# Combine weights transposed by VectorE in 32x32 blocks and carried between partitions by on-chip DMAs

## The chip, the cores and the metric

The kernel runs on the eight cores of one Trainium2 chip. Each core works on two of the sixteen images and shares nothing with the others. The metric is the device time in microseconds of the slowest core. Before the change the median of three runs is 195.27 us (195.02 to 195.33). Each core has TensorE (PE, matrix products and transposes, its weight loads listed as PEld), VectorE (DVE), ScalarE (ACT), GpSimd (POOL) and SyncE (SP, which issues the DMAs).

## The reference, cut to what matters

A deformable attention layer with a residual comes first and is not touched. The change is in the soft mixture of experts behind it, for each image with 256 tokens, 8 experts of 128 slots and width 256:

```python
xn = rms_norm(x, gamma_x)                               # x: layer-normed tokens
se = rms_norm(slot_embeds, gamma_slot)
logits = jnp.einsum('bsd,etd->bset', xn, se)            # 256 tokens x 1024 slots
dispatch = jax.nn.softmax(logits, axis=1)               # over the tokens
slots = jnp.einsum('bsd,bset->betd', xn, dispatch)
h = jax.nn.gelu(slots @ w1, approximate=False)
processed = h @ w2
combine = jax.nn.softmax(logits.reshape(b, s, e * t), axis=-1)   # over the slots
out = jnp.einsum('bnd,bsn->bsd', processed.reshape(b, e * t, d), combine)
```

## The kernel before, in words

The program is written in Bass, one list of instructions for each engine, with semaphores between them. The order on every engine is the order in which the calls stand at the end of that engine's function; nothing reorders it.

Products of the second part are split: each fp32 operand becomes a high part (fp32r) and a low part (the rest), and TensorE computes high x high, high x low and low x high (split_product, line 1287). Making a pair takes two instructions: ScalarE or VectorE rounds (comb_high is `copy` at line 929, hidden_high is the cast at line 768), and VectorE or GpSimd subtracts (low_part at line 470 on VectorE, hidden_low at line 355 on GpSimd).

For image p (0 or 1) the steps are: logit(p,n), four products into PSUM, copied to `logits` in SBUF (tokens on partitions). logitT, exp over the tokens and dispatch make the dispatch weights `disp`. hidden_in(p,n) multiplies tokens and w1 (z). up(p,i), i = 0..15, computes slot tile s = i // 2, half i % 2 of the hidden layer; ScalarE applies GELU (hidden(p,i), line 1104), VectorE makes the high part, GpSimd the low part. comb_exp(p,t) is the exponential over the slots, in place in `logits`, for token tile t. The product with the combine weights needs slots on partitions, so combine(p,k), k = 0..3, transposes two experts x two token tiles of `logits` on TensorE (four 128x128 transposes, line 1519) into a PSUM bank; comb_high(p,k) and comb_low(p,k) split it into `comb`. gather(p,s), eight pieces of three products, accumulates hidden tile s times combine tile s in four banks; it waits for comb_low(p, s // 2), for the first low part of tile s at piece 0 and the second at piece 4. down(p,t) multiplies by w2 and finish(p,t) adds the residual.

The other four PSUM banks form a ring (RING_USES, line 129): each use takes the next bank and waits until the reader of the use four places earlier is done (take_bank). hidden(p,i) waits for the low part of hidden tile i-2 as well, since `h_f` has two buffers.

On SP the queue holds the loads at the start, the load of w2 (line 319) and the four stores of the result (line 322), which wait for finish.

## Time and profile before

| | before |
|---|---|
| median of three runs | 195.27 us |
| profiled execution, its own time | 195.21 us |
| its span, core 1 | 193.4 us |
| PE busy | 182.3 us, 94% |
| PEld busy | 148.4 us, 77% |
| VectorE busy | 93.5 us, 48% |
| ScalarE busy | 95.1 us, 49% |
| GpSimd busy | 72.3 us, 37% |
| DMA engines, hardware queue | 11.0% of 16 engines' span |

The span runs from the first to the last instruction of the slowest core; the run's own time is 1.8 us longer. Busy time is the share in which an engine executes, and a busy TensorE is not TensorE at its peak. The chain of work that ended last is followed back from the last instruction; on the page 82% of the span is PE's, 6% VectorE's, 3% DMA's and 3% ScalarE's. The DMA engines work in the first tenth of the span and when w2 is loaded, at about 54 to 61 us.

### The profile page before, as it was taken

The page shows a single profiled execution, that of the slowest core. Times are in us where ns is not written, and L with a number is a line of the kernel's source. Part 1 is how long each engine was busy: PE and PEld are TensorE (multiplying, and loading weights), DVE is VectorE, ACT ScalarE, POOL GpSimd, SP SyncE. Part 2 cuts the span into 40 slices and gives each one's busy share as a digit, 9 for nine tenths or more (in the row PEclk, how much of TensorE's full clock was granted, in tenths as well). Part 3 has the DMA queues.
Part 4 walks back from the last instruction along what each step waited for, and adds up shares of the span by engine and source line. Part 5 has one row for each costly group of instructions (what it writes and reads, how often), then busy time and mean ns, then how long its engine had stood idle before and what let it go on. Part 6 is the DMA issues. An engine that isn't in the chain of part 4 may idle for free.

```text
span 193.4 us, 3045 instructions; the slowest of 8 cores (192.3 to 193.4 us)
## 1 busy us (share of the span) xinstructions
PE 182.3 (94%) x1147; PEld 148.4 (77%) x1147; DVE 93.5 (48%) x198; ACT 95.1 (49%) x184; POOL 72.3 (37%) x72
## 2 busy tenths in 40 slices
PE   6798899997789899999999999999999999999994
PEld 5566363551468688998988989898989998998993
DVE  1558764479338954494464376245611512321351
ACT  3179966787525987274023739837310331312330
POOL 2222859803630016545273004231410852462500
PEclk9999999999999999999999999999999999999999
DMA  5698100000053000000000000000010000000001
GB/s 124 176 300 255 42 0 2 2 3 0 0 127 93 0 0 0 2 3 0 0 0 3 2 2 0 3 0 0 0 31 0 27 0 3 0 0 3 0 0 54
DMA packets 4350, 6.08 MB, mean 31 GB/s; under 512 B 496, under 2 KB 3696, under 8 KB 4336
## 3 DMA queue, kind: packets, MB, share of 16 engines
q1 hardware_dynamic: 4336, 5.89, 11.0%
q8 instruction: 9, 0.15, 0.3%
q14 instruction: 5, 0.04, 0.1%
HBM read 5.37 MB, written 0.52 MB: 30 GB/s over the span
## 4 chain that ended last, share of the span: by engine, by line
PE 82%; DVE 6%; issue 3%; DMA 3%; ACT 3%; SPq 0%; ACTq 0%
PE bank L1287 38%; PE banks L1287 27%; DMA small_operands<-small 3%; PE banks L1414 2%; PE bank L1519 2%; PE bank L1510 2%; PE bank L1428 2%; PE bank L1500 2%; PE bank L1298 1%; PE bank L1350 1%; DVE slot_embT_lo L791 1%; PE banks L1398 1%; DVE h L615 1%; PE banks L1313 1%; PE bank L1437 1%
## 5 line engine op out<-in xcount | busy, mean ns | idle before, releaser
L355 POOL TENSOR_TENSOR hidden_lo<-h_f,hidden_hi 128x512 fp32r<-128x512 f32 x32 | 43.4, 1359 | 80.8 <-DVE hidden_hi L768 80.8
L1104 ACT ACTIVATE h_f<-bank,col_rec 128x512 f32<-128x512 f32 x32 | 21.8, 688 | 32.4 <-PE bank L1287 25.3
L1287 PE MATMUL banks<-comb_hi,hidden_hi 128*128 128x256 f32 x128 | 36.6, 286 | 0.0
L1287 PE MATMUL banks<-comb_lo,hidden_hi 128*128 128x256 f32 x128 | 36.2, 283 | 0.0
L1287 PE MATMUL banks<-comb_hi,hidden_lo 128*128 128x256 f32 x128 | 36.2, 283 | 0.0
L768 DVE CAST hidden_hi<-h_f 128x512 fp32r<-128x512 f32 x32 | 17.3, 540 | 35.2 <-ACT h_f L1104 19.4
L1287 PE MATMUL bank<-z_hi,disp_hi 128*128 128x512 f32 x64 | 26.1, 407 | 0.5 <-issue 0.5
L1287 PE MATMUL bank<-z_lo,disp_hi 128*128 128x512 f32 x64 | 25.2, 393 | 0.0
L1287 PE MATMUL bank<-z_hi,disp_lo 128*128 128x512 f32 x64 | 25.1, 393 | 0.0
L1287 PEld LDWEIGHTS banks<-comb_hi,hidden_lo 128*128 128x128 f32 x128 | 24.5, 191 | 0.3
L1287 PEld LDWEIGHTS banks<-comb_hi,hidden_hi 128*128 128x128 f32 x128 | 24.5, 191 | 0.3
L1287 PEld LDWEIGHTS banks<-comb_lo,hidden_hi 128*128 128x128 f32 x128 | 24.5, 191 | 0.0
L1287 PEld LDWEIGHTS bank<-z_hi,disp_hi 128*128 128x128 f32 x64 | 12.1, 188 | 3.0 <-issue 0.9
L1298 PE MATMUL bank<-blank 128*128 128x512 f32 x39 | 12.9, 462 | 1.5 <-POOL blank L412 1.5
L1287 PEld LDWEIGHTS bank<-z_lo,disp_hi 128*128 128x128 f32 x64 | 12.0, 188 | 2.8
L1287 PEld LDWEIGHTS bank<-z_hi,disp_lo 128*128 128x128 f32 x64 | 12.1, 189 | 2.1
L929 ACT ACTIVATE comb_hi<-bank 128x512 fp32r<-128x512 f32 x8 | 4.7, 595 | 15.7 <-PE bank L1519 15.7
L1298 PEld LDWEIGHTS bank<-blank 128*128 128x128 f32 x39 | 8.2, 220 | 4.7 <-issue 1.6
L1414 PE MATMUL banks<-h,small_operands 64*64 64x512 f32 x64 | 8.7, 615 | 1.0 <-DVE h L615 1.0
L1065 ACT ACTIVATE dispT<-bank,col_neg 128x256 f32<-128x256 f32 x16 | 7.4, 475 | 4.1 <-DVE col_neg L716 4.1
L1287 PE MATMUL bank<-w_hi,slot_embT_hi 128*128 128x256 f32 x32 | 9.1, 285 | 0.0
L1005 ACT ACTIVATE h<-banks,small_operands 128x1024 f32<-128x1024 f32 x7 | 7.8, 1115 | 2.6 <-PE banks L1398 2.6
(181 smaller groups left out, 345.0 us busy)
## 6 DMA issues: line engine op xcount, KB each, us to landing
w_in<-w SPq DMA_DIRECT2D x2, 1024.0 KB, 11.0
logits<-slot_embeds SPq DMA_DIRECT2D x1, 1024.0 KB, 14.2
small_operands<-small SPq DMA_DIRECT2D x1, 539.5 KB, 7.7
small_operands<-small SPq DMA_DIRECT2D x1, 521.5 KB, 9.1
xs<-x SPq DMA_DIRECT2D x2, 256.0 KB, 3.5
out<-xs SPq DMA_DIRECT2D x4, 128.0 KB, 1.9
small_operands<-small SPq DMA_DIRECT2D x1, 385.0 KB, 14.7
small_operands<-small SPq DMA_DIRECT2D x1, 212.5 KB, 6.4
```

Source lines behind the costliest of these rows:

```text
L355: pool.tensor_tensor(lo, h_f[:, i % 2], hi.bitcast(F32), ALU.subtract).then_inc(g.h_lo_ready, 1)
L768: dve.tensor_copy(h_p[s % 2][0][:, fh * BANK:(fh + 1) * BANK], h_f[:, i % 2]).then_inc(g.h_hi_ready, 1)
L929: return act.activation(dst, src, ACT.Copy, **kw)
L1005: act.activation(h1[:, d % 2], ps_pre, ACT.Relu, bias=col("cpb_b1")).then_inc(g.h1_ready, 1)
L1065: act.activation(dispT[:, slot], ring_bank("logitT", p, k)[:, e * TOK:(e + 1) * TOK], ACT.Exp, bias=col_neg[:, slot:slot + 1], accum_out=c ...
L1104: act.activation(h_f[:, i % 2], ring_bank("up", p, i)[:], ACT.Gelu, scale=col_rec[:, p, i // 2:i // 2 + 1])\
L1287: last = pe.matmul(ps, stationary[u], moving[v], start=first and i == 0 and j == 0, stop=final and i == len(steps) - 1 and j == len(TERMS) ...
L1298: pe.matmul((ring[RING_BANKS - 1] if bank is None else bank)[:], blank[:, 0:P], blank[:], start=True, stop=True)
L1414: last = pe.matmul(ps_h2[cols_out, tile(r, BANK)], w2[rows, rows], h1[rows, d % 2, tile(j, BANK)], start=True, stop=True)
L1428: last = pe.matmul(ps[pair * BLOCK:(pair + 1) * BLOCK], w3_pair[:], h2[d % H2_BUFS][:, tile(j, BANK)], start=True, stop=True)
L1500: last = pe.transpose(ps[:, e * TOK + t * P:e * TOK + (t + 1) * P], logits[:, t, tile(2 * k + e)], ident)
L1510: last = pe.transpose(ps[:, tile(e)], dispT[:, 4 * half + e, tile(t)], ident)
```

## The change

All combine() calls but combine(0,0) are gone from TensorE. In their place VectorE transposes `logits` in blocks of 32x32 (comb_blocks, one call for each token tile): within each group of 32 partitions, row a of a block becomes partition a. The blocks go to a new buffer `blocks`, sorted by the group of partitions that they belong on. SP then issues 16 DMAs from `blocks` to `turned`, both in SBUF, one for each pair of source group i and target group j, each with 32 partitions and one run in each: 1,536 bytes for image 0 (experts 2 to 7) and 2,048 bytes for image 1 (all eight). That is 48 KB and 64 KB a DMA. comb_high and comb_low of these experts read `turned` in place of a PSUM bank; comb_high waits for all 16 DMAs of the image. The uses of the ring for the removed calls are gone too, the copies of the next image's logits wait for the blocks in place of the transposes, and k_bd and v_bd are allocated ahead of the other early tiles.

```diff
--- before.py
+++ after.py
@@ -130,17 +130,14 @@
-    + _of(0, "up", 6) + _of(0, "comb", 1, 2) + _of(0, "up", 7, 8) + _of(1, "xnT", 0) + _of(0, "up", 9)
+    + _of(1, "proj", 0) + _of(0, "up", 6, 7, 8) + _of(1, "xnT", 0) + _of(0, "up", 9, 10) + _of(1, "logit", 0)
...
@@ -208,6 +205,8 @@
             def at(name, shape, dt=F32):
                 return sb(name, shape, dt, early_scope)
+            k_bd = at("k_bd", [P, PJG])
+            v_bd = at("v_bd", [P, IMAGES, P])
             stats, mv = at("stats", [P, TT, 6]), at("mv", [P, TT, 2])
             vv, rstd = at("vv", [P, TT]), at("rstd", [P, TT])
             xn_tok = at("xn_tok", [P, TT, DIM])
@@ -218,8 +217,6 @@
             th_g, vg_m2 = at("th_g", [P, PJ]), at("vg_m2", [P, PJ])
             w_samp = at("w_samp", [P, TT, 2 * KG])
             kv_m = at("kv_m", [P, HALVES, PJ, GROUPS])
-            k_bd = at("k_bd", [P, PJG])
-            v_bd = at("v_bd", [P, IMAGES, P])
             pos_in = at("pos_in", [P, COORDS, PJ, WIN], F32R)
             cpb_w1 = at("cpb_w1", [P, PAIRS * P], F32R)
             h1 = at("h1", [P, 2, DUO * CHUNK])
@@ -231,6 +228,7 @@
             attn = at("attn", [P, TT, PATCHES, KEYS, GROUPS])
         z1_p = parts("z1", [P, TILES, FF])
         z_p = z0_p, z1_p
+        blocks, turned = (sb(n, [P, TILES * ETS]) for n in ("blocks", "turned"))
         h2 = [h2_two[:, 0], h2_two[:, 1], xn_tok[:].rearrange("p t d -> p (t d)")]
@@ -244,6 +242,14 @@
+
+
+        SQUARE, SQUARES = 32, P // 32
+        by_source, by_target = (b[:].rearrange("p (q e t s) -> p q e t s", q=SQUARES, e=ET_TILES, t=TILES) for b in (blocks, turned))
+
+        def turned_parts(p):
+
+            return 2 if p == 0 else 0
@@ -266,7 +272,7 @@
             p_centred_ready p_xn_ready p_xnT_ready p_xnT_hi_ready p_xnT_lo_ready logits_ps_ready logits0_ready logits1_ready
             half_max_ready row_max_ready row_neg_ready logitsT_ready col_max_ready col_neg_ready dispT_ready col_rec_ready
             comb_exp_ready row_rec_ready disp_ps_ready disp_hi_ready disp_lo_ready z_ps_ready z_hi_ready z_lo_ready
-            combT_ready comb_hi_ready comb_lo_ready up_ready gelu_ready h_hi_ready h_lo_ready g_ps_ready g_bank_ready g_hi_ready
+            combT_ready blocks_ready turned_got comb_hi_ready comb_lo_ready up_ready gelu_ready h_hi_ready h_lo_ready g_ps_ready g_bank_ready g_hi_ready
             g_lo_ready out_ready y_ready stored"""
         g = type("Signals", (), {n: sem(n) for n in names.split()})
@@ -286,6 +292,12 @@
                     "logitT": (g.dispT_ready, ET_TILES * p + 2 * i + 2), "disp": (g.disp_lo_ready, 4 * p + i + 1),
                     "z": (g.z_lo_ready, 4 * p + i + 1), "comb": (g.comb_lo_ready, 4 * p + i + 1),
                     "up": (g.gelu_ready, 2 * ET_TILES * p + i + 1), "out": (g.y_ready, TILES * p + i + 1)}[step]
+
+        TURNS = (("comb", 0), ("comb", 1))
+
+        def turn(step, p):
+
+            return TURNS.index((step, p))
         taken = []
@@ -317,6 +329,15 @@
                 sp.wait_ge(g.w1_split, HALVES * FF_BANKS)
                 sp.dma_start(w2_in, w2.rearrange("(f p) d -> p f d", p=P)).then_inc(g.w2_got, 16)
+                for u, (step, p) in enumerate(TURNS):
+                    sp.wait_ge(g.blocks_ready, TILES * (u + 1))
+                    if u:
+                        sp.wait_ge(g.comb_lo_ready, 4 * p)
+                    some = slice(turned_parts(p), ET_TILES)
+                    for i in range(SQUARES):
+                        for j in range(SQUARES):
+                            sp.dma_start(by_target[j * SQUARE:(j + 1) * SQUARE, i, some], by_source[i * SQUARE:(i + 1) * SQUARE, j, some])\
+                                .then_inc(g.turned_got, 16)
                 for n in range(TT):
                     sp.wait_ge(g.y_ready, n + 1)
                     sp.dma_start(out[n // TILES, n % TILES], xs[:, n]).then_inc(g.stored, 16)
@@ -701,7 +722,8 @@
                     if p == 0:
                         dve.wait_ge(g.seT_ready, 4)
-                    wait(dve, g.combT_ready, 4 * p)
+                    wait(dve, g.combT_ready, p)
+                    wait(dve, g.blocks_ready, TILES * p)
                     dve.tensor_copy(logits[:, 1, half * BANK:(half + 1) * BANK], ring_bank("logit", p, 2 * half + 1)[:])\
                         .then_inc(g.logits1_ready, 1)
@@ -733,6 +755,16 @@
                         wait(dve, g.comb_exp_ready, TILES * p)
                         dve.tensor_scalar(row_neg[:], row_max[:], -1.0, None, ALU.mult).then_inc(g.row_neg_ready, 1)
+                def comb_blocks(p, t):
+
+                    u = turn("comb", p)
+                    dve.wait_ge(g.comb_exp_ready, TILES * p + t + 1)
+                    wait(dve, g.turned_got, 16 * SQUARES * SQUARES * u)
+                    first = turned_parts(p)
+                    dve.transpose(by_source[:, :, first:, t].rearrange("p j e a -> p e j a"),
+                                  logits[:, t, first * P:].rearrange("p (e j a) -> p e j a", j=SQUARES, a=SQUARE))\
+                        .then_inc(g.blocks_ready, 1)
+
                 def row_reciprocals(p):
                     dve.wait_ge(g.comb_exp_ready, TILES * p + TILES)
                     dve.reciprocal(row_rec[:, p], row_sum[:, p]).then_inc(g.row_rec_ready, 1)
@@ -751,8 +783,12 @@
                 def comb_low(p, k):
                     dve.wait_ge(g.comb_hi_ready, 4 * p + k + 1)
-                    hi, lo = (comb_p[j][:, 2 * k:2 * k + 2].rearrange("p e n -> p (e n)") for j in range(2))
-                    low_part(lo, ring_bank("comb", p, k)[:], hi).then_inc(g.comb_lo_ready, 1)
+                    if 2 * k < turned_parts(p):
+                        hi, lo = (comb_p[j][:, 2 * k:2 * k + 2].rearrange("p e n -> p (e n)") for j in range(2))
+                        low_part(lo, ring_bank("comb", p, k)[:], hi).then_inc(g.comb_lo_ready, 1)
+                    else:
+                        hi, lo = (comb_p[j][:, 2 * k:2 * k + 2].rearrange("p e (t i b) -> p i (e t) b", t=TILES, b=SQUARE) for j in range(2))
+                        low_part(lo, by_target[:, :, 2 * k:2 * k + 2].rearrange("p i e t b -> p i (e t) b"), hi).then_inc(g.comb_lo_ready, 1)
                 def hidden_high(p, i):
@@ -846,6 +882,8 @@
                 hidden_high(0, 1)
                 hidden_high(0, 2)
                 comb_low(0, 0)
+                comb_blocks(0, 0)
+                comb_blocks(0, 1)
                 col_reciprocals(0, 1)
                 disp_low(0, 2)
                 hidden_high(0, 3)
@@ -881,6 +919,8 @@
                 row_reciprocals(0)
                 z_low(1, 2)
                 hidden_high(0, 14)
+                comb_blocks(1, 0)
+                comb_blocks(1, 1)
                 disp_low(1, 0)
                 col_reciprocals(1, 0)
                 disp_low(1, 1)
@@ -1049,7 +1089,8 @@
                         act.wait_ge(g.seT_ready, 4)
-                    wait(act, g.combT_ready, 4 * p)
+                    wait(act, g.combT_ready, p)
+                    wait(act, g.blocks_ready, TILES * p)
                     copy(logits[:, 0, half * BANK:(half + 1) * BANK], ring_bank("logit", p, 2 * half)[:])\
                         .then_inc(g.logits0_ready, 1)
@@ -1087,12 +1128,16 @@
                     copy(z_p[p][0][:, t, fh * BANK:(fh + 1) * BANK], z_bank(p, n)[:]).then_inc(g.z_hi_ready, 1)
                 def comb_high(p, k):
-                    act.wait_ge(g.combT_ready, 4 * p + k + 1)
-
                     if p:
                         act.wait_ge(g.g_bank_ready, 4 * p)
-                    copy(comb_p[0][:, 2 * k:2 * k + 2].rearrange("p e n -> p (e n)"), ring_bank("comb", p, k)[:])\
-                        .then_inc(g.comb_hi_ready, 1)
+                    if 2 * k < turned_parts(p):
+                        act.wait_ge(g.combT_ready, p + k + 1)
+                        copy(comb_p[0][:, 2 * k:2 * k + 2].rearrange("p e n -> p (e n)"), ring_bank("comb", p, k)[:])\
+                            .then_inc(g.comb_hi_ready, 1)
+                    else:
+                        act.wait_ge(g.turned_got, 16 * SQUARES * SQUARES * (turn("comb", p) + 1))
+                        copy(comb_p[0][:, 2 * k:2 * k + 2].rearrange("p e (t i b) -> p i (e t) b", t=TILES, b=SQUARE),
+                             by_target[:, :, 2 * k:2 * k + 2].rearrange("p i e t b -> p i (e t) b")).then_inc(g.comb_hi_ready, 1)
                 def hidden(p, i):
@@ -1655,14 +1700,11 @@
                 dispatch(0, 3)
                 projection(1)
                 up(0, 6)
-                combine(0, 1)
-                combine(0, 2)
                 gather(0, 1, *every_piece)
                 up(0, 7)
                 up(0, 8)
                 prep_channels(1)
                 up(0, 9)
-                combine(0, 3)
                 gather(0, 2, *every_piece)
                 gather(0, 3, *every_piece)
                 up(0, 10)
@@ -1695,22 +1737,18 @@
                 up(1, 1)
                 up(1, 2)
                 up(1, 3)
-                combine(1, 0)
                 down(0, 0)
                 up(1, 4)
                 up(1, 5)
                 gather(1, 0, *every_piece)
                 down(0, 1)
-                combine(1, 1)
                 up(1, 6)
                 gather(1, 1, *every_piece)
                 up(1, 7)
-                combine(1, 2)
                 up(1, 8)
                 gather(1, 2, *every_piece)
                 up(1, 9)
                 up(1, 10)
-                combine(1, 3)
                 up(1, 11)
                 gather(1, 3, *every_piece)
                 up(1, 12)
```

On TensorE, around combine(0,1) and combine(0,2). Before, the transposes of `logits` stand between up(0,6) (products of z and disp) and gather(0,1):

```order
L1287 MATMUL bank<-z_hi,disp_hi 128x512
L1287 MATMUL bank<-z_hi,disp_lo 128x512
L1287 MATMUL bank<-z_lo,disp_hi 128x512
L1519 MATMUL bank<-small_operands,logits 128x128 x8
L1287 MATMUL banks<-comb_hi,hidden_hi 128x256
L1287 MATMUL banks<-comb_hi,hidden_lo 128x256
L1287 MATMUL banks<-comb_lo,hidden_hi 128x256
```

and now:

```order
L1332 MATMUL bank<-z_lo,disp_hi 128x512
L1332 MATMUL bank<-z_hi,disp_hi 128x512
L1332 MATMUL bank<-z_hi,disp_lo 128x512
L1332 MATMUL bank<-z_lo,disp_hi 128x512
L1332 MATMUL banks<-comb_hi,hidden_hi 128x256
L1332 MATMUL banks<-comb_hi,hidden_lo 128x256
L1332 MATMUL banks<-comb_lo,hidden_hi 128x256
```

The row of eight transposes is gone, and gather(0,1) follows up(0,6) directly. The same holds at five more places, with four transposes each.

On VectorE, around hidden_high(0,0) to hidden_high(0,4); hidden_hi is hidden_high, disp_lo is disp_low. Before:

```order
L721 RECIPROCAL col_rec<-col_sum 128x4
L768 CAST hidden_hi<-h_f 128x512 x3
L470 TENSOR_TENSOR comb_lo<-bank,comb_hi 128x512
L721 RECIPROCAL col_rec<-col_sum 128x4
L470 TENSOR_TENSOR disp_lo<-bank,disp_hi 128x512
L768 CAST hidden_hi<-h_f 128x512 x2
L470 TENSOR_TENSOR disp_lo<-bank,disp_hi 128x512
```

and now:

```order
L743 RECIPROCAL col_rec<-col_sum 128x4
L804 CAST hidden_hi<-h_f 128x512 x3
L491 TENSOR_TENSOR comb_lo<-bank,comb_hi 128x512
L764 STREAM_TRANSPOSE blocks<-logits 128x6x4x32 x2
L743 RECIPROCAL col_rec<-col_sum 128x4
L491 TENSOR_TENSOR disp_lo<-bank,disp_hi 128x512
L804 CAST hidden_hi<-h_f 128x512 x2
L491 TENSOR_TENSOR disp_lo<-bank,disp_hi 128x512
```

Two block transposes have come between comb_low(0,0) and the reciprocals, ahead of disp_low(0,2) and hidden_high(0,3).

On VectorE again, at hidden_high(0,14) and (0,15). Before:

```order
L470 TENSOR_TENSOR z_lo<-bank,z_hi 128x512
L768 CAST hidden_hi<-h_f 128x512
L470 TENSOR_TENSOR disp_lo<-bank,disp_hi 128x512
L721 RECIPROCAL col_rec<-col_sum 128x4
L470 TENSOR_TENSOR disp_lo<-bank,disp_hi 128x512
L470 TENSOR_TENSOR z_lo<-bank,z_hi 128x512
L768 CAST hidden_hi<-h_f 128x512
```

and now:

```order
L491 TENSOR_TENSOR z_lo<-bank,z_hi 128x512
L804 CAST hidden_hi<-h_f 128x512
L764 STREAM_TRANSPOSE blocks<-logits 128x8x4x32 x2
L491 TENSOR_TENSOR disp_lo<-bank,disp_hi 128x512
L743 RECIPROCAL col_rec<-col_sum 128x4
L491 TENSOR_TENSOR disp_lo<-bank,disp_hi 128x512
L491 TENSOR_TENSOR z_lo<-bank,z_hi 128x512
L804 CAST hidden_hi<-h_f 128x512
```

Two larger block transposes, those of image 1, stand ahead of disp_low(1,0), disp_low(1,1), z_low(1,3) and hidden_high(0,15). On SP the 32 DMAs stand between the load of w2 and the stores. On ScalarE the order is as before.

## Rows read from the trace of the kernel before

**Rows 1.** Both dies: us from first to last instruction, mean granted TensorE clock.
```profile
die 0 (median of its cores): 192.9 us, clock 1.000
die 1 (median of its cores): 193.1 us, clock 1.000
```

**Rows 2.** Window on core 1: busy us and instructions (x) of each engine.
```profile
core 1: us, PE busy (x) PEld busy (x) DVE busy (x) ACT busy (x) POOL busy (x), PEclk, DMA share, GB/s
67.30:190.60 123.30, 123.20 (x804) 111.71 (x804) 51.99 (x102) 51.32 (x92) 44.30 (x33) 1.00 0.01 4
```

**Rows 3.** Chain of waits: start us, us, what.
```profile
82.94 0.87 PE bank L1519 x8
...
91.25 0.44 PE bank L1519 x4
...
162.97 0.44 PE bank L1519 x4
```

**Rows 4.** Groups by shape, VectorE: count, busy us, mean ns of one.
```profile
L727 DVE TENSOR_REDUCE half_max<-logits 128x2 f32<-128x1024 f32 x4 | 4.9, 1215 | 0.1
...
L470 DVE TENSOR_TENSOR w_lo<-w_in,w_hi 128x2048 fp32r<-128x2048 f32 x1 | 2.3, 2277 | 0.0
```

**Rows 5.** VectorE's timeline: start us, us, instruction, [idle before and releaser].
```profile
76.59 0.17 DVE L721 RECIPROCAL col_rec<-col_sum 128x4 f32<-128x4 f32 x1
...
78.25 0.42 DVE L768 CAST hidden_hi<-h_f 128x512 fp32r<-128x512 f32 x1
```

**Rows 6.** ScalarE's timeline around the second and third combine copies.
```profile
81.22 0.69 ACT L1104 ACTIVATE h_f<-bank,col_rec 128x512 f32<-128x512 f32 x1
83.41 1.09 ACT L929 ACTIVATE comb_hi<-bank 128x512 fp32r<-128x512 f32 x2 [1.50 <-PE bank L1519]
84.39 1.92 ACT L929 ACTIVATE w_hi<-w_in 128x2048 fp32r<-128x2048 f32 x1
86.19 0.69 ACT L1104 ACTIVATE h_f<-bank,col_rec 128x512 f32<-128x512 f32 x1
```

**Rows 7.** Timeline of SP's queue, DMA issues.
```profile
4.10 0.43 SPq L314 DMA_DIRECT2D logits<-slot_embeds  x1
4.57 2.60 SPq L315 DMA_DIRECT2D small_operands<-small  x1
53.90 0.38 SPq L319 DMA_DIRECT2D w_in<-w  x1
```

**Rows 8.** DMA issues: count, KB each, median us to landing.
```profile
xs<-x SPq DMA_DIRECT2D x2, 256.0 KB, 3.5
out<-xs SPq DMA_DIRECT2D x4, 128.0 KB, 1.9
```

**Rows 9.** Chain of waits, where up(0,9) begins.
```profile
89.86 1.39 PE bank L1287 x6
```

**Rows 10.** VectorE, then GpSimd, then the chain (gather(0,6), (0,7)).
```profile
125.50 0.69 DVE L470 TENSOR_TENSOR disp_lo<-bank,disp_hi 128x512 fp32r<-128x512 f32 x1 [0.82 <-ACT disp_hi L929]
...
127.37 0.42 DVE L768 CAST hidden_hi<-h_f 128x512 fp32r<-128x512 f32 x1
...
124.76 1.28 POOL L355 TENSOR_TENSOR hidden_lo<-h_f,hidden_hi 128x512 fp32r<-128x512 f32 x1 [3.63 <-DVE hidden_hi L768]
127.86 1.29 POOL L355 TENSOR_TENSOR hidden_lo<-h_f,hidden_hi 128x512 fp32r<-128x512 f32 x1 [1.81 <-DVE hidden_hi L768]
...
125.70 5.75 PE banks L1287 x48
```

**Rows 11.** ScalarE at the second image's first combine copy.
```profile
137.96 0.60 ACT L929 ACTIVATE comb_hi<-bank 128x512 fp32r<-128x512 f32 x1 [2.49 <-PE bank L1519]
```

**Rows 12.** VectorE's split of w2 and GpSimd beside it.
```profile
96.66 2.28 DVE L470 TENSOR_TENSOR w_lo<-w_in,w_hi 128x2048 fp32r<-128x2048 f32 x1
...
96.82 3.27 POOL L355 TENSOR_TENSOR hidden_lo<-h_f,hidden_hi 128x512 fp32r<-128x512 f32 x1 [0.36 <-DVE hidden_hi L768]
```

**Rows 13.** ScalarE behind down(0,1).
```profile
151.79 0.69 ACT L1104 ACTIVATE h_f<-bank,col_rec 128x512 f32<-128x512 f32 x1 [1.36 <-POOL hidden_lo L355]
```

More of the change, by code:

```diff
@@ L132 @@
     + _of(0, "pv", 0) + _of(0, "seT", 2) + _of(0, "proj", 0) + _of(0, "seT", 3) + _of(0, "last", 2) + _of(0, "lastT", 2)
-    + _of(0, "xnT", 0) + _of(0, "last", 3) + _of(0, "logit", 0)
-    + _of(0, "logit", 1) + _of(0, "lastT", 3) + _of(0, "logit", 2) + _of(0, "logitT", 0, 1) + _of(0, "logit", 3)
-    + _of(0, "logitT", 2, 3) + _of(0, "disp", 0, 1) + _of(0, "up", 0, 1, 2) + _of(1, "pv", 0) + _of(0, "up", 3)
-    + _of(0, "comb", 0) + _of(0, "disp", 2) + _of(0, "up", 4, 5) + _of(0, "disp", 3) + _of(1, "proj", 0)
-    + _of(0, "up", 6) + _of(0, "comb", 1, 2) + _of(0, "up", 7, 8) + _of(1, "xnT", 0) + _of(0, "up", 9)
-    + _of(0, "comb", 3) + _of(0, "up", 10) + _of(1, "logit", 0) + _of(0, "up", 11) + _of(1, "logit", 1)
-    + _of(0, "up", 12, 13) + _of(1, "logit", 2, 3) + _of(1, "logitT", 0, 1, 2) + _of(1, "z", 0, 1)
-    + _of(1, "logitT", 3) + _of(0, "up", 14, 15) + _of(1, "z", 2, 3) + _of(1, "disp", 0, 1, 2, 3)
-    + _of(1, "up", 0, 1, 2, 3) + _of(1, "comb", 0) + _of(0, "out", 0) + _of(1, "up", 4, 5) + _of(0, "out", 1)
-    + _of(1, "comb", 1) + _of(1, "up", 6, 7) + _of(1, "comb", 2) + _of(1, "up", 8, 9, 10) + _of(1, "comb", 3)
-    + _of(1, "up", 11, 12, 13, 14, 15) + _of(1, "out", 0, 1))
+    + _of(0, "xnT", 0) + _of(0, "last", 3) + _of(0, "logit", 0, 1) + _of(0, "lastT", 3) + _of(0, "logit", 2)
+    + _of(0, "logitT", 0, 1) + _of(0, "logit", 3) + _of(0, "logitT", 2, 3) + _of(0, "disp", 0, 1) + _of(0, "up", 0, 1, 2)
+    + _of(1, "pv", 0) + _of(0, "up", 3) + _of(0, "comb", 0) + _of(0, "disp", 2) + _of(0, "up", 4, 5) + _of(0, "disp", 3)
+    + _of(1, "proj", 0) + _of(0, "up", 6, 7, 8) + _of(1, "xnT", 0) + _of(0, "up", 9, 10) + _of(1, "logit", 0)
+    + _of(0, "up", 11) + _of(1, "logit", 1) + _of(0, "up", 12, 13) + _of(1, "logit", 2, 3) + _of(1, "logitT", 0, 1, 2)
+    + _of(1, "z", 0, 1) + _of(1, "logitT", 3) + _of(0, "up", 14, 15) + _of(1, "z", 2, 3) + _of(1, "disp", 0, 1, 2, 3)
+    + _of(1, "up", 0, 1, 2, 3) + _of(0, "out", 0) + _of(1, "up", 4, 5) + _of(0, "out", 1)
+    + _of(1, "up", 6, 7, 8, 9, 10, 11, 12, 13, 14, 15) + _of(1, "out", 0, 1))
 RING_BANKS = 4
```

## The prediction

> **What bounds the kernel.** I read the cores and dies first: both dies at full granted clock with medians of 192.9 and 193.1 us, beside the 193.4 us of core 1, the longest, so no die is special [rows 1]. The profiled execution took 195.21 us, 1.8 us more than its span, and stands 0.06 us under the median of 195.27 of the three runs; I work from 195.21 and carry the 0.06 over at the end. The windows come next: from 67.3 us to 190.6 us TensorE is busy 123.2 of 123.3 us, while VectorE and ScalarE have 52 us each [rows 2]. So in this stretch anything taken off TensorE shortens the kernel, as long as nobody makes TensorE wait instead. The chain of waits says the same: it stays on TensorE there, and the transposes of the combine weights stand in it as pieces of their own [rows 3]. A removed transpose is therefore a full gain, and the question is what the new route makes TensorE wait for.
>
> **What goes.** Seven of the eight combine() calls, four transposes of 128x128 each. They sit in the chain as one piece of 0.87 us (two calls), and as five of 0.44 us, from 91.25 to 162.97 us [rows 3]: 0.87 + 5 x 0.44 = 3.07 us. The ring of four PSUM banks is used seven times less; the uses that come closer together wait for GELU outputs or sums that are finished long before, so I cost that at nothing. comb_high and comb_low stay, but read SBUF. ScalarE copies 128x2048 from SBUF in 1.92 us, so 128x512 in some 0.6 us, where two from PSUM took 1.09 [rows 6]: I allow 0.08 us for the pair.
>
> **What comes, first image (stall A).** VectorE gets two 32x32 block transposes of 128x768 behind comb_low(0,0), which lets the next instruction begin at 76.59 us [rows 5]. The trace has no such instruction. Nearest are one-input and two-input passes from SBUF at one element per cycle: 128x1024 in 1.215 us, 128x2048 in 2.277 us, which is 1.04 ns an element and 0.15 us fixed [rows 4]; 128x768 is 0.95 us. Lower bound: the rate of the cast, 128x512 in 0.42 us [rows 5], gives 0.56 us. Upper bound: the same pass held up by a GpSimd instruction, 1.29 us more once. I take 0.95, so the blocks are done at 78.45 us. What they push back on VectorE is hidden_high(0,3), from 78.25 to about 79.1 us; GpSimd's low part then ends at 80.9 instead of 80.0 us, and ScalarE's next GELU began at 81.22 anyway [rows 5, 6]: covered.
>
> Then SP issues 16 copies of 48 KB. Its queue is idle there. In the burst at the start an issue takes 0.43 us with 0.04 before the next, a single one later 0.38 [rows 7]. I take 0.43 from start to start. Bounds: 0.38 and 0.48; the 2.60 us of the ninth [rows 7] is behind several MB still in flight, and here each engine has two packets a copy. From issue to landing the quickest kind took 1.9 us, the loads of x 3.5 us [rows 8]; I take 1.9, with 1.5 as an estimate for a copy of half the bytes and 3.5 as the upper end. The last one has landed at 78.5 + 15 x 0.43 + 1.9 = 86.85 us.
>
> Who waits: ScalarE, in order. comb_high(0,1) stands right behind the GELU that ends at 81.91 us, and now waits for all 16 copies, where it waited for TensorE until 83.41. Queued behind it are comb_high(0,2), the split of w2 (1.92 us) and hidden(0,6). Before, the start of comb_high to the end of hidden(0,6) took 86.88 - 83.41 = 3.47 us [rows 6]; with the two SBUF reads 3.55. So hidden(0,6) ends at 90.4 us. Its output frees the bank that up(0,9) takes (four ring uses earlier it was up(0,6)). Without the 0.87 us TensorE reaches up(0,9) at 89.86 - 0.87 = 88.99 us [rows 9]. Stall A = 90.4 - 88.99 = 1.4 us. gather(0,2), next, needs comb_low(0,1) only, done 0.7 us after the cast behind hidden(0,6), inside the 1.39 us of up(0,9). By the bounds A is 0 (blocks in 0.56, 0.38 an issue, 1.5 to land: 84.95, hidden(0,6) at 88.5) to 3.8 us (0.48 an issue, 3.5 to land: 89.2).
>
> The Trainium skill ("DMA: Bandwidth & Descriptors", Rules for kernel authors) warns that transfers under 64 KB are mostly overhead and asks to coalesce them, and in Anatomy of one DMA gives about 2.0 us fixed for each; with 2.0 in place of 1.9 the stall would be 1.5 us. The trace agrees on the size (1.9 us) but also shows that issues go out 0.47 us apart while earlier ones are in flight [rows 7].
>
> **Second image (stall B).** Two transposes of 128x1024, 1.21 us each at the same rate, stand behind hidden_high(0,14), so from 124.6 to 126.95 us. Before, the next instruction, a dispatch low part, began at 125.50 [rows 10]. Everything behind moves by 1.45 us: hidden_high(0,15) from 127.37 to 128.8, GpSimd's low part of it from 127.86-129.15 to 129.3-130.6 us. gather(0,7) needs that at its fifth piece: gather(0,6) and (0,7) run 5.75 us from 125.70 [rows 10], so the fifth piece of the second is at 125.70 + 0.75 x 5.75 = 130.0. The cover was 0.85 us; stall B = 1.45 - 0.85 = 0.6 us. Bounds: 0 (0.69 us each) to 1.9 us, if the transposes also wait for the 1.28 us of GpSimd that start at 124.76. The copies, 64 KB each, land at 127.0 + 15 x 0.43 + 1.9 = 135.4; ScalarE is free for comb_high(1,0) at 135.47, where it waited for TensorE until 137.96 [rows 11]. Hidden, and in the worst case 2.5 us may be lost there before TensorE sees any.
>
> **Port.** The low parts of the combine weights now have both inputs in SBUF. The one of w2 has too, and while it ran 2.28 us from 96.66 GpSimd's low part took 3.27 instead of 1.29 us, ending 1.15 us after it [rows 12]. So seven times GpSimd may be 0.7 us late. The tightest place is gather(1,1), which now follows down(0,1) by one up() of 1.39 us instead of up() plus combine(): its fifth piece comes 2.83 us after down(0,1) ends at 149.35, and the low part it needs is done about 2.4 us after (ScalarE, waiting for it, goes on at 151.79) [rows 13]. No comb_low stands between; 0.4 us of cover remains, and I cost the port at nothing.
>
> **Sum.** -3.07 + 1.4 + 0.6 = -1.07 us: 195.21 - 1.07 = 194.14; with the 0.06, and rounding, 194.1 to 194.2. I say 194.1 us.
>
> **Rivals.**
> 1. *Copies in time.* Two-port rate for the transposes and issues at 0.38 us: A and B vanish, the whole 3.07 us is gained, 192.1 us; 192.7 with B alone. For it: the mid-kernel issue of 0.38 us. Against: ScalarE asks for the data 3.4 us after the blocks are ready, and 16 issues alone take longer than that; only slack behind it helps. Chance 0.17.
> 2. *Copies late, slower.* ScalarE's in-order wait for the first batch passes the gain. With B at 0.6 the break-even is A = 2.47 us, last landing at 87.9 us, 1.1 us later than I have it: 0.50 us an issue with 1.9 to land, or 0.43 with 3.0. Landing like the loads of x (3.5 us) at 0.48 an issue gives A = 3.8 us: 196.5 us. Blocks twice as dear per element add 1.9 us to A and 2.4 to B on top. Chance 0.21, without the part within 0.2%.
> 3. *The lock.* The transposes wait for GpSimd, as GpSimd waited for the w2 split [rows 12]: B = 1.9, 195.4 us, no change. Against: no one-input pass at full element rate overlaps GpSimd in the trace, so this is open. Chance 0.12. The Trainium skill ("SBUF — State Buffer", Who interferes with whom) keeps that lock to two-port modes and two SBUF inputs; by it a one-element-per-cycle transpose would not take it, and B stays 0.6.
>
> **How the numbers follow.** The forecast, both stalls of a part of the gain, has 0.50, with its own range 193.3 to 194.9 us. 195.27 +- 0.2% (what a measurement here can tell from no change) is 194.9 to 195.7. Faster: rival 1 and nearly all of the forecast, 0.65. Same: rival 3 and the near side of rival 2, 0.14. Slower: 0.21. The range, from rival 1 to most of rival 2: 192.3 to 196.2 us.
>
> **What would show it.** Right: ScalarE idle about 5 us before the first comb_hi from turned, released by DMA; TensorE idle once before up(0,9), 1 to 2 us, and once inside gather(0,7), about half a us; four PE pieces of 128x128 fewer in each gap, TensorE else gapless. SP's 16 rows at 0.43 us from start to start, landing 1.9 us; STREAM_TRANSPOSE rows of 0.95 and 1.21 us. Wrong: issues above 0.5 us or landing above 3 us (slower), transposes stretched beside GpSimd (rival 3), or new idle time of TensorE after 143 us, which I cost at nothing.

## The result: slower, 200.8 us

| | before | after |
|---|---|---|
| median, same chip | 195.16 us (195.02 to 195.33) | 200.78 us (200.75 to 200.89) |
| ratio | | 1.029 (95%: 1.027 to 1.031) |
| span of the profiled execution | 193.4 us | 199.0 us |
| VectorE busy | 93.5 us | 100.2 us |
| DMA, hardware queue | 11.0% | 13.9% |

The forecast was 194.1 us, 192.3 to 196.2. The time lies outside, on the other side. All eight cores are alike: spans of 198.1 to 199.0 us at a mean granted clock of 0.981 to 0.983, where it was 1.0 before. I read core 2. Some executions are several per cent longer, with the cores of one die at a lower granted clock; every time in this document is the median of the others, and of experiment 8, which had no others, one undisturbed core is read. First the chain of waits of the changed kernel (start us, us, what), from SP's copies of image 0 to gather(0,2):

```profile
80.89 0.59 SPq L339
...
82.79 1.57 SPq L339
...
88.20 0.59 SPq L339
88.83 1.91 DMA turned<-blocks
...
91.29 0.61 ACT comb_hi L969
91.91 1.80 ACT w_hi L969
93.70 0.58 ACT h_f L1149
94.29 0.04 issue
94.33 2.93 PE bank L1332 x6
97.26 6.90 PE banks L1332 x48
```

Before, this stretch of the chain was TensorE's alone. Now it runs through fifteen issues one by one, the landing of the sixteenth (its 1.91 us are counted from the start of its issue at 88.83), and ScalarE's queue. Two things are new in the last two rows as well: up(0,9), six products, takes 2.93 us where [rows 9] has 1.39, and gather(0,2) 6.90 us where a gather of 48 products has 5.75 [rows 10]. The windows of the changed kernel on core 2 say why (PE busy us and PEclk, the granted clock, are what to read):

```profile
core 2: us, PE busy (x) PEld busy (x) DVE busy (x) ACT busy (x) POOL busy (x), PEclk, DMA share, GB/s
80.00:88.80 8.80, 8.80 (x56) 7.76 (x54) 5.78 (x13) 1.18 (x2) 4.10 (x4) 1.00 0.28 70
88.80:94.30 5.50, 0.10 (x1) 0.00 (x0) 0.00 (x0) 3.54 (x5) 0.00 (x0) 0.88 0.11 27
94.30:97.30 3.00, 2.97 (x8) 2.40 (x9) 2.99 (x4) 1.73 (x3) 1.66 (x1) 0.50 0.00 0
97.30:100.70 3.40, 3.40 (x21) 3.40 (x21) 0.06 (x1) 0.69 (x1) 1.29 (x1) 0.64 0.00 0
100.70:104.00 3.30, 3.30 (x30) 3.30 (x29) 2.61 (x4) 0.00 (x0) 1.75 (x2) 1.00 0.00 0
```

TensorE stands still from 88.7 to 94.3 us. Its granted clock falls to 0.50, half of 2.4 GHz, inside that stretch (hence the 0.88 of the second window) and stays there until about 99.7 us, 5.4 us into the work behind it (hence the 0.64 of the fourth). So the idle stretch is paid for a second time: 2.93 - 1.39 + 6.90 - 5.75 = 2.69 us.

The second stall, from the same chain further on:

```profile
131.01 0.42 DVE hidden_hi L804
131.43 2.28 DVE blocks L764 x2
133.71 0.57 DVE disp_lo L491
...
135.54 0.35 DVE hidden_hi L804
135.89 0.07 issue
135.96 1.29 POOL hidden_lo L376
137.24 0.04 issue
137.29 1.70 PE banks L1332 x12
```

gather(0,6) and (0,7) take 138.99 - 132.45 = 6.54 us instead of 5.75: 0.79 us lost. After 139 us TensorE has no gap, and the four transposes of image 1 are a full gain. The sixteen copies of image 1 are not hidden from ScalarE, though: its first split of them begins at 145.22 us after 2.22 us of waiting, where the prediction had them in time and 2.5 us as the most that could be lost there before TensorE sees any. By that figure, with another 0.3 us image 1 would have had a stall of its own.

The sum of the profiled execution: -3.07 (transposes gone) + 5.59 (idle, 88.74 to 94.33) + 2.69 (clock) + 0.79 - 0.08 (an earlier start of this stretch) = 5.9 us; the chains end at 191.06 and 196.84 us, 5.8 apart, and the last store lands in 1.7 instead of 1.9 us: 5.6 us, as the medians say.

### The profile page after: what moved, and what is told of

Read it like the earlier page. It is cut to its first block, busy times and chain, and to the rows that moved or that the text cites. A ratio compares the mean times of both kernels' runs of the same rounds, so it can differ in the third digit from the quotient of the medians.

```text
span 199.0 us, 3021 instructions; the slowest of 8 cores (198.1 to 199.0 us)
## 1 busy us (share of the span) xinstructions
PE 183.3 (92%) x1119; PEld 148.8 (75%) x1119; DVE 100.2 (50%) x202; ACT 95.1 (48%) x184; POOL 74.1 (37%) x72
## 3 DMA queue, kind: packets, MB, share of 16 engines
q1 hardware_dynamic: 5872, 7.73, 13.9%
## 4 chain that ended last, share of the span: by engine, by line
PE 71%; DVE 10%; ACT 6%; SPq 5%; issue 4%; POOL 2%; DMA 1%; ACTq 0%; POOLq 0%
PE bank L1332 33%; PE banks L1332 22%; SPq L339 5%; PE bank L1343 5%; PE banks L1459 2%; DVE blocks L764 2%; PE bank L1473 2%; PE bank L1545 2%; ACT h_f L1149 1%; POOL hidden_lo L376 1%; PE bank L1395 1%; DVE slot_embT_lo L827 1%; DMA turned<-blocks 1%; DVE h L636 1%; ACT w_hi L969 1%
## 5 line engine op out<-in xcount | busy, mean ns | idle before, releaser
L376 POOL TENSOR_TENSOR hidden_lo<-h_f,hidden_hi 128x512 fp32r<-128x512 f32 x32 | 45.3, 1416 | 85.0 <-DVE hidden_hi L804 85.0
L804 DVE CAST hidden_hi<-h_f 128x512 fp32r<-128x512 f32 x32 | 19.2, 602 | 37.8 <-ACT h_f L1149 24.1
L1332 PE MATMUL banks<-comb_hi,hidden_hi 128*128 128x256 f32 x128 | 37.1, 290 | 0.5 <-POOL hidden_lo L376 0.5
L1332 PEld LDWEIGHTS banks<-comb_hi,hidden_hi 128*128 128x128 f32 x128 | 25.2, 197 | 1.2 <-POOL hidden_lo L376 0.7
L1332 PEld LDWEIGHTS banks<-comb_hi,hidden_lo 128*128 128x128 f32 x128 | 25.1, 196 | 0.5
L1332 PEld LDWEIGHTS banks<-comb_lo,hidden_hi 128*128 128x128 f32 x128 | 25.1, 196 | 0.0
L1343 PE MATMUL bank<-blank 128*128 128x512 f32 x39 | 14.0, 499 | 1.5 <-POOL blank L433 1.5
L1343 PEld LDWEIGHTS bank<-blank 128*128 128x128 f32 x39 | 9.1, 243 | 4.9 <-issue 1.6
L969 ACT ACTIVATE comb_hi<-turned 128x512 fp32r<-128x512 f32 x7 | 4.2, 622 | 11.2 <-DMA turned<-blocks 11.2
L1332 PE MATMUL bank<-w_hi,slot_embT_lo 128*128 128x256 f32 x32 | 9.1, 283 | 0.0
```

Of the source, the lines that this page charges most:

```text
L376: pool.tensor_tensor(lo, h_f[:, i % 2], hi.bitcast(F32), ALU.subtract).then_inc(g.h_lo_ready, 1)
L804: dve.tensor_copy(h_p[s % 2][0][:, fh * BANK:(fh + 1) * BANK], h_f[:, i % 2]).then_inc(g.h_hi_ready, 1)
L969: return act.activation(dst, src, ACT.Copy, **kw)
L1332: last = pe.matmul(ps, stationary[u], moving[v], start=first and i == 0 and j == 0, stop=final and i == len(steps) - 1 and j == len(TERMS) ...
L1343: pe.matmul((ring[RING_BANKS - 1] if bank is None else bank)[:], blank[:, 0:P], blank[:], start=True, stop=True)
```

## The experiments

The kernel before took 194.99 to 195.12 us on the chips of these runs. "Before" in a ratio is its time beside the experiment.

### 1. Is the clock a cost of its own?

```diff
                 prep_channels(1)
+                for _ in range(24):
+                    pe.matmul(ps_g[0], blank[:, 0:P], blank[:], start=False, stop=False)
                 up(0, 9)
```

> The kernel after, with 24 products of zeros (128x128 by 128x512, added to an open accumulation bank, so that nothing changes in it) on TensorE just ahead of up(0,9), where it stands idle for 5.6 us. Theory (the idle stretch costs twice: 5.6 us itself and then 2.7 us at the lower granted clock): the zeros take 24 x 0.23 = 5.5 us inside the stretch, the clock stays at 1.0 and the 2.7 us go: 200.8 - 2.7 = 198.1 us. Rival (up(0,9) and gather(0,2) are slow because of operands or port traffic, not of the idle time): the slow stretch stays, 200.8 us or more.

Measured: 198.84 us (198.13 to 199.16), ratio 1.017 (1.014 to 1.021). The chain of this run:

```profile
89.72 5.49 PE banks L1708 x24
95.22 1.52 PE bank L1332 x6
```

On this core TensorE reaches the stall 1.0 us later than in the changed kernel (89.72 for 88.74), and the products of zeros end at 95.21 us, 0.2 us after the GELU for which TensorE would have waited. Yet the kernel is 1.9 us faster: up(0,9) takes 1.52 us, the 48 products behind it 5.75, and the clock is 1.00 on all cores. The lower clock is a term of its own. The time is still 0.7 us above the expected 198.1.

### 2. The splits of the carried weights behind two GELUs

```diff
-                comb_high(0, 1)
-                comb_high(0, 2)
                 w2_high()
                 hidden(0, 6)
                 hidden(0, 7)
                 prep_normT(1)
+                comb_high(0, 1)
+                comb_high(0, 2)
                 hidden(0, 8)
```

> The kernel after, with comb_high(0,1) and comb_high(0,2) moved on ScalarE from ahead of the split of w2 to behind prep_normT(1): same DMAs at the same times. Theory (TensorE stands because hidden(0,6) is queued behind copies that wait for DMAs): up(0,9) starts on time at 88.9 us, then gather(0,2) waits for its combine weights, landed at 90.8 plus 0.62 and 0.69 us, about 1.9 us of idle time and no lower clock: 200.8 - 5.6 - 2.7 + 1.9 = 194.4 us. Rival (the data are simply late for gather(0,2), whatever the order): the idle time only moves, 199 us or more.

Measured: 196.26 us (196.01 to 197.0), ratio 1.006 (1.004 to 1.008): 4.5 us faster than the changed kernel, but 1.9 above the expectation. Four of the cores, and then windows of core 2:

```profile
core 1: 192.2 us, clock 1.000
core 2: 194.3 us, clock 0.991
core 4: 192.7 us, clock 1.000
core 5: 194.3 us, clock 0.991
```

```profile
89.90:92.10 2.20, 0.10 (x2) 0.05 (x1) 0.85 (x2) 1.52 (x3) 0.00 (x0) 0.97 0.09 22
92.10:94.50 2.40, 2.40 (x11) 2.40 (x12) 0.78 (x2) 0.43 (x2) 1.28 (x1) 0.50 0.00 0
```

Six cores have 191.6 to 192.7 us at full clock; cores 2 and 5 have 194.3. Core 2 idles 2.1 us ahead of gather(0,2) and core 5 idles 1.9, and on both a clock of 0.50 follows, which stretches that gather by about 1.5 us. On core 1 with 1.9 us at the same place, core 6 with 2.1 and core 4 with 2.3, none follows. So near 2 us the length of the idle stretch alone does not decide; what does is open. The kernel's time is that of the slowest core, so two such cores of eight are enough for it to count in full.

### 3 and 4. Each image alone

One image by the new route, the other by TensorE as before. The core of the edit for image 1 alone, with image 0's ring uses and waits put back too:

```diff
-            return 2 if p == 0 else 0
+            return ET_TILES if p == 0 else 0
...
-                comb_blocks(0, 0)
-                comb_blocks(0, 1)
...
                 up(0, 6)
+                combine(0, 1)
+                combine(0, 2)
...
                 up(0, 9)
+                combine(0, 3)
```

Image 0 alone is the mirror of it: comb_blocks(1, 0) and (1, 1) out, the four combine(1, k) back.

> Image 0 as in the kernel before (transposes on TensorE), image 1 by blocks and DMAs. Theory: four transposes less, 4 x 0.44 = 1.76 us, against the 0.8 us that gather(0,7) waits because the block transposes of image 1 stand ahead of hidden_high(0,15): 195.2 - 1.8 + 0.8 = 194.2 us. Rival (the DMA route costs in image 1 too, by late combine weights or port conflicts): 195.2 us or more.

> Image 0 (but for the first pair) by blocks and DMAs, image 1 as in the kernel before. Theory: 3 x 0.44 = 1.3 us gained, 5.6 us of idle time and 2.7 us of low clock lost: 195.2 + 7.0 = 202.2 us. Rival (loss spread over both images): about 198 us.

Measured: image 1 alone 194.08 us, ratio 0.995 (0.994 to 0.996), so about -0.95 = -4 x 0.44 + 0.8; image 0 alone 201.92 us, ratio 1.034 (1.031 to 1.037). Both are as expected. The whole loss belongs to image 0, and the small gain of image 1 already has its stall in it.

### 5 and 6. The blocks earlier

```diff
                 col_reciprocals(0, 0)
+                comb_blocks(0, 0)
+                comb_blocks(0, 1)
                 hidden_high(0, 0)
...
                 comb_low(0, 0)
-                comb_blocks(0, 0)
-                comb_blocks(0, 1)
...
                 row_reciprocals(0)
+                comb_blocks(1, 0)
+                comb_blocks(1, 1)
                 z_low(1, 2)
                 hidden_high(0, 14)
-                comb_blocks(1, 0)
-                comb_blocks(1, 1)
```

> Change: the block transposes of image 0 stand ahead of hidden_high(0,0), some 6 us earlier on VectorE, those of image 1 behind row_reciprocals(0), ahead of z_low(1,2); nothing else moves, ScalarE's order is as in the changed kernel. Theory (the 12.4 us of the first batch of issues and copies, then ScalarE's in-order wait, make the idle stretch and the lower clock behind it): the first blocks are done at about 72.3 us, the last copy has landed 12.4 us later, at 84.7, hidden(0,6) ends at 84.7 + 3.55 = 88.2 us, before TensorE reaches up(0,9) at 88.9; stall, clock loss and the stall in gather(0,7) vanish: 195.1 - 3.07 = 192.0 to 192.4 us. Rival (the transfers or the transposes cost TensorE elsewhere, as by late low parts of gather(0,0)): more idle time of TensorE before 80 us, 194 us or more.

Measured: 192.61 us, ratio 0.988 (0.986 to 0.990), 8 us faster than the changed kernel from the order of four instructions. No clock term, no stall before up(0,9) or in gather(0,7). It is 0.2 us above the upper end of the expectation. The full gain on this chip would be 194.99 - 3.07 = 191.9 us; of the 0.7 us left over it, 0.6 is one wait of TensorE (us in total, times, longest):

```profile
PE bank L1555 <- ACT h_f L1149: 0.6, 1, 0.6
```

Both transposes stand ahead of hidden_high(0,0), which begins at 72.07 us instead of 71.28; GpSimd's low part and the next GELU follow late.

Experiment 6 adds the order of experiment 2.

> Change: as the run before, and on ScalarE the second and third combine copies also stand behind prep_normT(1), as in the second experiment. Theory: with 3 us more slack for the copies no core shows idle time of TensorE of 1.9 us, so no lower clock: 192.0 to 192.4 us, like the run before; if the run before still idles by some tenths of a us on single cores, this one is the faster of the two. Rival (the order on ScalarE makes gather(0,2) late whatever the copies do): idle time before gather(0,2) remains and the time is 194 to 196 us, as in the second experiment.

Measured: 193.56 us, ratio 0.993 (0.992 to 0.995). A miss: it is 0.95 us slower than 5. TensorE waits another 0.6 us ahead of gather(0,2), for comb_low(0,1), and that gather takes 6.00 us for 5.75. comb_high(0,1) now stands behind a copy that needs a TensorE transpose ending at 89.7 us, so the split is late although the data have been there for 6 us. The rival's mechanism holds, at a smaller price.

### 7. Two queues issue

```diff
-                    for i in range(SQUARES):
+                    for i in range(SQUARES if u else 2):
...
                 disp_high(0, 2)
+                act.wait_ge(g.blocks_ready, TILES)
+                for i in range(2, SQUARES):
+                    for j in range(SQUARES):
+                        act.dma_start(...).then_inc(g.turned_got, 16)
                 disp_high(0, 3)
```

> Change: of the 16 copies of image 0 eight are issued by SP and eight by ScalarE behind disp_high(0,2), which then has its issues in the way of disp_high(0,3) and hidden(0,5). Theory (an issue costs its own queue 0.63 us, engine by engine): each queue needs 8 x 0.63 = 5 us and one long issue perhaps 1.6 us, both done by about 84.5 us, the last landed at about 86.4 instead of 90.7; ScalarE's GELU of up(0,5) is 5 us later, so up(0,8) waits some 2 to 3 us for its bank, but not for the copies: 194 to 198 us, and issue rows of 0.59 us on both queues. Rival (issues share one generator of descriptors): rows of about 1.2 us on both queues while both issue, the last landed at 90 us or later, time 200 us or more.

Measured: 195.68 us, ratio 1.004 (1.003 to 1.006). The issues of image 0 on both queues (min/median/max ns, first and last start):

```profile
L339 SPq DMA_DIRECT2D turned<-blocks x8: 572/592/2317, 77.8 to 84.0; - x8
L1259 ACTq DMA_DIRECT2D turned<-blocks x8: 580/630/2004, 77.8 to 84.0; - x8
```

Side by side, an issue costs 0.59 and 0.63 us, not 1.2: each queue pays its own, and the rival of a shared generator falls. The data are there at 86.2 instead of 90.7 us. Time is lost where ScalarE's issues stand ahead of disp_high(0,3): on core 2 TensorE waits 1.7 us for xn_f and 0.9 for a GELU (0.2 to 0.9 on the cores). The Trainium skill ("DMA: Bandwidth & Descriptors", Issuing engines are not separate DMA queues) says that issuing from several engines saves only the time that a sequencer takes to issue, usually little. The rows agree with the mechanism; here that time was the large one.

### 8. What sets the time of an issue

```diff
+                    if u == 0:
+                        group([(spare_at(n % 6, ...), blank[0:32, 0:384].bitcast(F32)) for n in range(12)])
+                        group([(spare_at(n), blank[:, 0:384].bitcast(F32)) for n in range(6)])
+                        group([(spare_at(n, slice(32, 64)), small[0:32, ...]) for n in range(6)])
...
```

group issues the copies that it is given and waits for them; spare is read by nobody, small lies in device memory.

> Added to the changed kernel on SP, behind the 16 copies of image 0: six groups of DMAs into a buffer that nobody reads, each group waited for before the next begins: 12 from SBUF of 32 partitions x 1536 bytes, then 6 of each kind: SBUF 128 partitions x 1536 bytes, device memory 32 rows x 1536 bytes, SBUF 32 partitions x 64 bytes, SBUF 16 partitions x 1536 bytes, device memory 128 rows x 1536 bytes. Theory (an issue costs by the number of pieces and not by bytes, and more for SBUF sources than for device memory): 0.59 us for 32 partitions of either width, below 0.5 us for 32 rows of device memory, more than 0.8 us for 128 partitions, less than 0.5 us for 16. Rival (the queue is full and paces the issues by the transfers): 64 byte pieces issue in 0.4 us or less, and the first six of a group go out faster than the later ones.

Measured: 210.2 us for the whole kernel, which is not compared, as the probe adds its own copies. The rows are of core 0, whose clock of 0.983 is that of the changed kernel. The groups in their order, min/median/max ns of an issue:

```profile
L348 SPq DMA_DIRECT2D spare<-blank x12: 590/590/592, 89.3 to 96.2; - x12
...
L348 SPq DMA_DIRECT2D spare<-blank x6: 523/609/611, 98.2 to 101.4; - x6
...
L348 SPq DMA_DIRECT2D spare<-small x6: 352/421/423, 103.7 to 106.0; - x6
...
L348 SPq DMA_DIRECT2D spare<-blank x6: 562/590/593, 108.5 to 111.7; - x6
...
L348 SPq DMA_DIRECT2D spare<-blank x6: 507/590/598, 114.7 to 117.8; - x6
...
L348 SPq DMA_DIRECT2D spare<-small x6: 357/432/614, 119.7 to 122.2; - x6
```

32 partitions of 1,536 bytes, 128 of them, 32 of 64 bytes and 16 of 1,536 bytes all take 0.59 to 0.61 us from SBUF to SBUF; from device memory 32 rows take 0.42 and 128 rows 0.43. Neither theory is right: not the number of pieces, and not the transfers. What goes with the price is the two ends. The stores of the result, from SBUF to device memory, agree with that (changed kernel):

```profile
L343 SPq DMA_DIRECT2D out<-xs x4: 332/345/366, 148.4 to 196.9; - x4
```

So 0.34 to 0.43 us with device memory at one end, 0.59 with SBUF at both.

### 9. A version that beats both

The blocks of image 0 on both sides of hidden_high(0,0), in VectorE's idle time; those of image 1 as in experiment 5:

```diff
                 col_reciprocals(0, 0)
+                comb_blocks(0, 0)
                 hidden_high(0, 0)
+                comb_blocks(0, 1)
                 hidden_high(0, 1)
```

> Change: as in the fifth experiment, but the two block transposes of image 0 stand on VectorE at both sides of hidden_high(0,0) (where VectorE idled 0.75 and 1.25 us before), not both ahead of it. Theory: hidden_high(0,0) begins at 71.3 us as in the kernel before, not at 72.1, so the idle 0.6 us of TensorE ahead of dispatch(0,2) is gone; the blocks are done at 72.6 instead of 72.1 us, the copies have landed at about 83.9, hidden(0,6) ends at about 87.5, still before TensorE reaches up(0,9) at 88.3: 192.71 - 0.6 = 192.1 us, the whole 3.07 us gained to within 0.2. Rival (the stall ahead of dispatch(0,2) had another cause, or another one takes its place): 192.7 us or more.

Measured: 192.05 us (191.79 to 192.12), ratio 0.984 (0.983 to 0.985). That is 195.12 - 3.07, all that the removed transposes were worth. VectorE's timeline of this run:

```profile
70.36 0.95 DVE L764 STREAM_TRANSPOSE blocks<-logits 128x768 f32<-128x768 f32 x1
71.23 0.40 DVE L804 CAST hidden_hi<-h_f 128x512 fp32r<-128x512 f32 x1
71.55 0.97 DVE L764 STREAM_TRANSPOSE blocks<-logits 128x768 f32<-128x768 f32 x1
72.87 0.43 DVE L804 CAST hidden_hi<-h_f 128x512 fp32r<-128x512 f32 x1 [0.35 <-ACT h_f L1149]
```

Its chain of waits, where stall A was:

```profile
88.46 0.44 PE bank L1511 x4
88.89 1.61 PE bank L1332 x6
90.51 5.75 PE banks L1332 x48
```

The casts begin at 71.2 and 72.9 us as in the kernel before. The data come later than expected, at 85.27 us for 83.9:

```profile
85.27 1.15 ACT L969 ACTIVATE comb_hi<-turned 128x512 fp32r<-128x512 f32 x2 [3.46 <-DMA turned<-blocks]
```

The issues take the 10.1 us that their number gives, none above 0.60, but the last copy lands 3.2 us after its issue began instead of 1.9. The GELU behind it, hidden(0,6), begins at 88.14 and ends at about 88.8 us, just before TensorE asks for it at 88.89: on this core the slack is used up, and the time held with nothing to spare. up(0,9) takes 1.61 for 1.39 us; why is not shown. The clock stays at 1.00.

### 10 and 11. Half the copies, half the bytes

Experiment 10 carries image 0 in eight copies of 96 KB:

```diff
-                    for i in range(SQUARES):
+                    n = 1 if u else 2
+                    for i in range(0, SQUARES, n):
                         for j in range(SQUARES):
-                            sp.dma_start(by_target[..., i, some], by_source[..., j, some])
+                            sp.dma_start(by_target[..., i:i + n, some], by_source[..., j // n * n:j // n * n + n, some])
```

Experiment 11 carries it in sixteen of 24 KB:

```diff
-                    some = slice(turned_parts(p), ET_TILES)
+                    some = slice(turned_parts(p), ET_TILES if u else 5)
```

> Change: image 0 is carried by eight copies of 96 KB in place of sixteen of 48 KB, the same bytes; the pieces don't all go to the partitions where they belong, so the combine weights of image 0 are other numbers. Nothing else changes. Theory (the number of issues sets when the data are there): the last issue ends at 78.4 + 8 x 0.63 = 83.4 us, or 84.4 if one of them is long, the data are there at about 85.3 to 86.4, hidden(0,6) ends at 88.9 to 90.0, TensorE idles 0 to 1 us before up(0,9), no lower clock, the 0.8 us in gather(0,7) stays: 192.8 to 194 us. Rival (the bytes set it): the data are there at 90 us as before, idle 5 us, 200 us or more.

> Change: the sixteen copies of image 0 carry three experts each in place of six, 24 KB; the splits behind them read these three for all, so the combine weights of image 0 are other numbers. Nothing else changes. Theory (the number of issues sets it): SP's batch takes 10 to 11 us as before, the data are there at about 90.5, idle 5.5 us before up(0,9) and a lower clock behind it: 200.5 to 201 us, at most 0.2 less for the landing. Rival (the bytes set it): the batch is shorter by half, the data there by 86 us: 194 us.

Measured: 194.08 us with half the copies, ratio 0.995 (0.993 to 0.996), and 200.53 us with half the bytes (a single run). ScalarE's timelines of 10 and then 11, in each the first split of carried weights:

```profile
86.36 1.15 ACT L970 ACTIVATE comb_hi<-turned 128x512 fp32r<-128x512 f32 x2 [4.69 <-DMA turned<-blocks]
```

```profile
90.24 1.15 ACT L972 ACTIVATE comb_hi<-turned 128x512 fp32r<-128x512 f32 x2 [8.33 <-DMA turned<-blocks]
```

In the changed kernel that row is at 90.76 with 8.94 us of waiting. Half the bytes bring the data 0.5 us earlier and the kernel 0.2 us; half the issues bring them 4.4 us earlier, and with them the 2.7 us of the clock. This is the direct test of the cause: the number of issues, not the bytes, set the end. The 194.08 is just above the expected 192.8 to 194, since one of the eight issues took 1.98 us and TensorE still idles 1.2 us on the core read (0.5 to 1.2 on the eight, at a clock of 1.00).

## Why the prediction was wrong, by its own steps

- **What bounds the kernel, what goes.** Right. TensorE gained the 3.07 us; experiment 9 shows them whole. The two SBUF splits took 1.15 us as a pair.
- **Block transposes.** Right: 0.95 us forecast and 0.95 measured, 1.22 for 1.21. The blocks of image 0 were done at 78.35 for 78.45.
- **Time of an issue. This is the step that failed.** I took 0.43 us from start to start, bounds 0.38 and 0.48 [rows 7]. Measured: 0.59 and 0.04 before the next, 0.63, and one of 1.57. The last copy landed at 90.74 instead of 86.85 us: 15 x 0.20 = 3.0 from the pitch, 1.0 from the long one, and 0.1 back because the first issue went out that much earlier. A small part could be read from the prediction's own rows: they show 0.47 us from start to start (0.43 and 0.04), and I took 0.43 (15 x 0.04 = 0.6 us). The rows that I read are loads from device memory, and they cost the same in experiment 8; a copy with both ends in SBUF stood nowhere in the trace of before. Why it is dearer to issue stays open. Its row was missing, yet I bounded it as if a near row were the same operation. Rival 2 had the right mechanism and named 0.50 us an issue as its break-even, but I held the upper end of the price below that point and kept its chance at 0.21.
- **Landing.** Right for the copy that counts: the last one took 1.9 us, as [rows 8] has for the stores; copies near the long issue took 3.0. The Trainium skill ("DMA: Bandwidth & Descriptors", Anatomy of one DMA) has about 2.0 us of fixed time for a DMA that GpSimd issues; SP issues these, and the 1.9 of the trace is close to it. The rule in Rules for kernel authors of the same page of the Trainium skill, to coalesce transfers under 64 KB, would have been the warning had I given it a price: experiment 10 bears it out, but through the number of issues, since experiment 11 with 24 KB a copy pays the same for each.
- **ScalarE's queue.** Right: from the first split to the end of hidden(0,6) 3.55 us forecast, 3.53 measured (90.76 to 94.29, and 94.33 for up(0,9)). Stall A was thus 5.6 us, not 1.4: 3.9 of the 4.2 from the later landing, and 0.25 because TensorE was there at 88.74 and not 88.99 us.
- **The clock. A term that was not in the sum.** I counted idle time at its own length. 5.6 us of it had 2.7 us of slower products behind it, 2.7 of the 9.1 us that the two stalls and the clock cost together. Experiment 1 shows it alone.
- **Stall B.** Right: 0.79 for 0.6 us, by the route that was named. Costing the copies of image 1 at nothing held by luck as much as by the argument: they came 2.2 us late for ScalarE, and the whole of that was slack.
- **The port and rival 3.** Right to cost nothing. The transposes of image 1 ran 1.22 us each while GpSimd's low part took its usual 1.29 from 131.51. The Trainium skill ("SBUF — State Buffer", Who interferes with whom) says that VectorE with one SBUF input and outside its two-port modes does not contend with GpSimd; these rows agree. The low parts with both inputs in SBUF did collide once beside GpSimd, 1.77 us for VectorE's and 1.66 for 1.29 for GpSimd's, and that cost TensorE nothing, as forecast.
- **The place.** Rival 1 said that ScalarE asks for the data 3.4 us after the blocks are ready. I took the order as given and asked only what it costs; experiment 9 shows that VectorE's idle time 6 us earlier (0.75 and 1.25 us before two casts) held both transposes.

The miss of 6.7 us in numbers: 4.2 of stall A, 2.7 of clock, 0.2 of stall B, and 0.3 back from the start and the last store.

## What to carry to other kernels

Count the issues of a batch of small DMAs before its bytes, price them from a row with the same two ends, and where no such row exists let the upper bound reach past the break-even point. Price idle time of TensorE above its own length, since the products behind a long gap can run at half clock and the slowest core decides. A route with a long latency belongs as early as its input allows, in idle time of its engine: four instructions moved turned 1.029 into 0.984.

## What the runs showed of the hardware

- An issue on SP takes 0.59 us for a copy from SBUF to SBUF, whatever its size (64 to 1,536 bytes a partition, 16 to 128 partitions), and 0.34 to 0.43 us where one end is device memory. Two queues issue side by side, each at its own price (experiment 7).
- In about half of the batches one issue takes longer, 1.09 to 1.88 us as the longest of a core in those read of the changed kernel, up to 2.3 with two queues. The first batches of experiments 5, 6 and 9 on the core read have none, nor have the twelve issues of experiment 8. The traces show what it comes with: one of the core's own queues that load instructions (q8 and q14 of the profile, 9 and 5 packets in the whole execution) starts a packet within 0.8 us of the start of every long issue (85 of 85, in the changed kernel and experiments 1 to 7 and 9 to 11, all cores). Of the 160 batches there 78 have such a packet and a long issue, 81 have neither, and one has the packet alone. On core 2 of the changed kernel the packets start at 82.50 and 82.54 us, and the copies issued at 82.15 and 82.79 land after 3.0 and 2.9 us. This is a coincidence in time; no experiment moved those packets.
- The idle stretch of TensorE in the changed kernel, 4.8 to 5.7 us by core, was followed by a granted clock of 0.50 on all eight cores, and cost 2.7 us more on the core read. In experiment 2 stretches of 1.9 and 2.1 us on two cores were followed by it, and others of 1.9, 2.1 and 2.3 us were not; nor were those of 0.5 to 1.2 us in experiment 10.
- A block transpose of fp32 takes 0.95 us for 128x768 and 1.22 for 128x1024, so about 1.05 ns an element and 0.14 us fixed, with no stretch beside GpSimd.
